# New transfer costs, key order and pair rule in the planner of an eight-core attention kernel, and three rows less in its key tile

## The chip, the cores and the metric

One Trainium2 chip, eight cores. Each core runs the same program on two of the sixteen batches, and the cores do not talk to each other. The time is that of the slowest core, in microseconds of the device; lower is better. The engines are named PE (TensorE), DVE (VectorE), ACT (ScalarE), POOL (GpSimd) and SP (SyncE). Each takes its instructions strictly in program order and waits for the others at semaphores. Transfers are issued by SP, ACT or POOL.

## The reference

A decoder of several sublayers: `x` (256 rows of 128 per batch) attends to itself and to a context of 1601 rows of 128, and a linear attention over the context ends it. All softmax attentions have 16 heads of 8 dimensions. Cut to what matters:

```
x = L0(ctx, x)    # self attention, norm, cross attention to ctx, norm, feed-forward, norm
x = L1(x, ctx)    # norm, causal self attention, norm, cross attention, norm, feed-forward
x = L2(x, ctx, mask)   # cross attention with a mask on the keys, norm
x = L3(x, ctx)    # phi = elu: attn = phi(q) (phi(k)^T v) / (phi(q) . sum phi(k)); norm
attention: softmax(q k^T / sqrt(8) (masked)) v, per head, then @ wo + bo
```

## The kernel before

A job `(p, b)` is sublayer p (0 self, 1 cross, 2 causal self, 3 cross, 4 masked cross) for batch b of the core; the text writes job 4.1 for p = 4, b = 1. The two batches run interleaved.

One attention job goes through these tasks. `qproj` projects the queries (PE) and ACT copies them out of a bank (L1243, L1244); `qsplit` splits them into three bf16 parts on DVE; `qr` (four quads of four heads) picks the parts into rows of `qx` by matmuls (L1046) and ACT copies. A cross job needs its context first: `load_ctx` brings the transposed context into `ctx_n`, `kproj` projects it in four chunks of 400 columns (L1062, copies by ACT L1271, L1279), `ksplit` splits each chunk on POOL (L886, L891, L888), `kstore` writes three parts to DRAM (L857), and `kspread` reads them back into the rows of `kx`, two transfers of 1.2 MB (L1562). `vproj` makes the values (L1067).

The scores' maxima are taken first, from score matmuls of their own: task `mx` computes 128 queries by 512 keys for two heads, one into each of two banks (L1085), and DVE reduces each bank (L1378). `nm` and `mt` turn the maxima into three rows of `qx`. Then `st` computes scores with the maximum already taken off (L1006), ACT exponentiates them (L1199), `pv` multiplies by the values (L1024), and `qc` copies the sums. `tsu`, `tat`, `op`, `ln`, `nl`, `f0`, `f1`, `ff`, `tX`, `tT` close a job. The last attention needs the context in its natural layout: `load_ctxn` (SP), then phi by `phik1` (POOL L1630), `phik2` (ACT L1308), `phik3` (DVE), and `kv` (PE L1161).

Three PSUM banks (`WORK_BANKS`), the ring, serve `mx` and nearly all other small matmuls; `mx` needs two of them.

A row of `kx` and `qx` per half: rows 0 to 2 hold the maxima (in `qx`) against ones (in `kx`), rows 3 to 5 ones against a mask, 6 to 53 the parts of one head. The task `clear` (SP, L952) writes rows 0 to 5 of the first cross job's `kx`, for both halves and both batches, from constants in `hid`.

The order is written by `make_plan`, a list scheduler that runs when the program is built. Each task has stages in `stages(t)`: engine and duration, with "dma" for the part in which no engine is held. It keeps the time at which each engine is free and the time at which each of the three banks comes free (`ring`), takes the tasks that can start within `NEARLY` = 0.32 us of the soonest one, and of these the one with the lowest `urgency`. `HOP` = 0.2 us lies between stages and tasks. Some ranks: maxima 1.5, `mt` 1, scores and values 5, most others 0; self attention is 2 lower and the first batch 0.5 lower. Some dependencies stand only in the planner (`clear` on `load_x`, `load_rest` on `kspread`): on the chip the engine then waits only for the semaphores that the code names. Each engine walks through the list `PLAN` and runs its part of every task, so the list is the program order of PE, ACT, DVE, POOL and SP alike.

Of the kernel before, what the change touches and what calls it, by code (L numbers as in the profile page):

```python
# [28 lines left out]
B = B_ALL // CORES  # L29
# [27 lines left out]
PART_ROWS = 6  # L57
ALL_ROWS = PART_ROWS + HEAD_ROWS

# [89 lines left out]
HOP = 0.2  # L149
NEARLY = 0.32  # L150
# [4 lines left out]
def stages(t):  # L155
# [5 lines left out]
    if name == "clear":  # L161
        return [("sp", 2 * DMA_ISSUE), ("dma", 5.0 if cross else DMA_LATENCY)]
    if name == "load_ctx":
        return [("act", 2 * DMA_ISSUE), ("dma", 7.0)] if j == FIRST_CROSS else [("sp", DMA_ISSUE), ("dma", 5.0)]
    if name == "load_rest":
        return [("sp", 3 * DMA_ISSUE), ("dma", 10.0)]
    if name == "load_soon":
        return [("sp", 5 * DMA_ISSUE), ("dma", 4.0)]
    if name == "load_mask":
        return [("sp", DMA_ISSUE), ("dma", DMA_LATENCY)]  # L170
    if name == "load_ctxn":
        return [("sp", 1.3), ("dma", 5.0)]
    if name == "qproj":
        return [("pe", 0.5), ("act", 0.6)]
    if name == "kproj":
        return [("pe", 0.7 if cross else 0.5), ("act", 0.9 if cross else 0.6)]
    if name == "vproj":
        return [("pe", 0.85), ("dve" if j.p in (0, 1) else "act", 0.6)]
    if name == "qsplit":
        return [("dve", 1.8)]  # L180
    if name == "ksplit":
        return [("pool", 1.45 if t[2] in ("part0", "part1") else 0.9)] if cross else [("dve", 0.4)]
    if name == "kstore":
        return [("pool", 1.0), ("dma", 4.0)]
    if name == "kspread":
        return [("pool", 1.4), ("dma", 12.0)]
    if name == "qr":
        return [("pe", 0.75), ("act", 0.62)]
    if name == "kr":
        return [("pe", 0.75), ("dve", 0.7)]  # L190
    if name == "mx":
        return [("pe", 0.7 if j.p == CAUSAL else 0.26), ("dve", 1.28)]
    if name == "mxt":
        return [("pe", 0.15), ("dve", 0.78)]
    if name == "nm":
        return [("dve", 0.25 if cross else 0.02), ("pool", 1.7)]
    if name == "mt":
        return [("pe", 0.5), ("act", 1.2)]
    if name == "st":
        return [("pe", 0.7 if j.p == CAUSAL else 0.28), ("act", 0.99)]  # L200
    if name == "pv":
        return [("pe", 0.46 if t[3] == "tail" else 0.92)]
    if name == "qc":
        return [("act", 0.35)]
# [43 lines left out]
LATER = 1  # L248

LATER1 = 0  # L250

# [13 lines left out]
def urgency(t):  # L265
    name, j = t[0], t[1]
    later = (LATER if j == Job(0, 1) else 0) + (LATER1 if j == Job(1, 1) else 0)
    if name in ("kproj", "vproj") and (kind(j) == SELF or j.p == 1):
# [65 lines left out]
def make_plan():  # L334
    plan, done, waiting = [], {}, {}
    free = {e: 0.0 for e in ("pe", "act", "dve", "pool", "sp")}
# [45 lines left out]
    for j in jobs:  # L382
# [6 lines left out]
        if j.p == FIRST_CROSS.p:  # L389
            add("clear", j, after=[("load_x", Job(0, B - 1))])  # L390
# [35 lines left out]
    def ready_time(t):  # L426
# [4 lines left out]
        for n in range(len(work_fills(t))):  # L431

            time = max(time, ring[n] - n * stages(t)[0][1] / 2)
# [1265 lines left out]
```

## Time and profile before

| what | us |
|---|---|
| median of 3 runs | 781.22 |
| lowest and highest | 774.96, 782.77 |
| the profiled execution, its own time | 775.63 |
| its span, slowest core (core 0) | 773.8 |
| spans of all cores | 761.9 to 773.8 |
| busy in it: PE, DVE, ACT, POOL | 645.2, 527.1, 478.5, 164.0 |

The span runs from the first instruction to the last of the slowest core; all timeline numbers are from the span's start. The granted clock is a share of TensorE's full 2.4 GHz: 1.00 is that level and 0.50 is 1.2 GHz; a window in which both occur shows a mean. Busy sums say how long an engine had an instruction in work, not that it worked at its peak.

### The profile page before, as it was taken

Reading aid. Unit: us, or ns where it says so; the run is one execution under the profiler, and the core shown is the slowest. Engines: PE = TensorE matmul, PEld = TensorE weight load, DVE = VectorE, ACT = ScalarE, POOL = GpSimd, SP = SyncE. Lnnn points to the kernel's source line nnn. Section 1 sums busy time; section 2 is a strip of 40 time slices with the busy share of each in tenths; the row PEclk is TensorE's granted clock in tenths of the full one; section 3 lists DMA queues with packets and bytes.
Section 4 is the critical chain, followed back from the end, with each engine's and each line's share of the span. In section 5 each row is a group of like instructions: output and inputs, shape, how many; then the busy total and the mean of one; then the engine's idle time right before and its main releaser. Section 6 shows DMA issues by size and latency. Waiting matters only on the chain.

```text
span 773.8 us, 15941 instructions; the slowest of 8 cores (761.9 to 773.8 us)
## 1 busy us (share of the span) xinstructions
PE 645.2 (83%) x6316; PEld 293.4 (38%) x6316; DVE 527.1 (68%) x1007; ACT 478.5 (62%) x639; POOL 164.0 (21%) x343
## 2 busy tenths in 40 slices
PE   4697779999989998897999893888995989989882
PEld 3353523333434334453533341333352543333321
DVE  5566368888866785858678672478973478888804
ACT  2377524788758477673777674376874637767670
POOL 2154410633125100101002521450022200000000
PEclk9899955999998999987999997898998878997885
DMA  5124999004743000280001039330084100000000
GB/s 102 41 66 127 140 292 135 2 3 129 95 77 129 1 3 1 42 130 2 1 2 44 1 128 154 67 129 2 1 110 69 44 1 2 1 3 8 2 1 7
DMA packets 12672, 44.33 MB, mean 57 GB/s; under 512 B 1218, under 2 KB 6340, under 8 KB 12470
## 3 DMA queue, kind: packets, MB, share of 16 engines
q0 software_dynamic: 5440, 29.84, 20.1%
q1 hardware_dynamic: 6872, 12.53, 6.8%
q8 instruction: 50, 0.82, 0.5%
q10 hardware_dynamic: 288, 0.95, 0.4%
q14 instruction: 22, 0.18, 0.1%
HBM read 27.67 MB, written 15.04 MB: 55 GB/s over the span
## 4 chain that ended last, share of the span: by engine, by line
PE 59%; DVE 13%; ACT 10%; DMA 10%; issue 5%; POOL 1%; ACTq 0%; SPq 0%; POOLq 0%; DVEq 0%
PE out_bank L1024 20%; PE work L1085 11%; PE score L1006 9%; DVE part_max L1378 8%; PE work L1046 5%; DMA ctx_n<-in_ctxT_dram 5%; ACT probs L1199 4%; DMA kx<-k_parts 3%; ACT qx L1218 2%; PE work L1067 2%; PE work L1062 2%; DMA ctx_n<-in_ctx_dram 2%; ACT qx L1254 2%; PE work L1099 1%; PE work L1161 1%
## 5 line engine op out<-in xcount | busy, mean ns | idle before, releaser
L1378 DVE TENSOR_REDUCE part_max<-work 128x1 f32<-128x512 f32 x576 | 364.3, 683 | 97.7 <-PE work L1085 94.8
L1199 ACT ACTIVATE probs<-score 128x1024 f32<-128x1024 f32 (+1 forms) x344 | 334.5, 1023 | 78.8 <-PE score L1006 69.6
L1085 PE MATMUL work<-kx,qx 54*128 54x512 bf16 (+2 forms) x896 | 191.4, 353 | 41.0 <-DVE part_max L1378 18.6
L1024 PE MATMUL out_bank<-probs,vx 128*9 128x256 f32 (+1 forms) x2752 | 193.4, 396 | 5.0 <-ACT probs L1199 4.3
L1006 PE MATMUL score<-qx,kx 54*128 54x256 bf16 (+1 forms) x1376 | 140.7, 289 | 9.5 <-ACT probs L1199 6.8
L1085 PEld LDWEIGHTS work<-kx,qx 54*128 54x128 bf16 x896 | 52.1, 95 | 176.0 <-issue 87.0
L1024 PEld LDWEIGHTS out_bank<-probs,vx 128*9 128x9 f32 (+1 forms) x2752 | 59.0, 91 | 87.3 <-issue 49.2
L1006 PEld LDWEIGHTS score<-qx,kx 54*128 54x128 bf16 (+1 forms) x1376 | 63.6, 100 | 67.9 <-ACT probs L1199 28.3
L1218 ACT CAST qx<-work 3x512 bf16<-3x512 f32 x80 | 46.0, 575 | 45.3 <-PE work L1113 44.0
L1603 POOL CAST max_part<-neg_max 128x8 bf16<-128x8 f32 x40 | 8.1, 202 | 286.8 <-DVE neg_max L1388 222.5
L1046 PE MATMUL work<-q_part,pick_q 128*128 128x256 bf16 x240 | 42.1, 326 | 13.5 <-DVE q_part L1397 5.6
L1381 DVE TENSOR_REDUCE neg_max<-work 128x2 f32<-128x512 f32 x64 | 41.5, 688 | 16.9 <-PE work L1085 15.1
L1254 ACT ACTIVATE qx<-work,ones_q 128x512 bf16<-128x512 f32 x40 | 27.5, 687 | 37.3 <-PE work L1046 36.5
L1046 PEld LDWEIGHTS work<-q_part,pick_q 128*128 128x128 bf16 x240 | 24.7, 113 | 29.6 <-issue 9.4
L1617 POOL TENSOR_SCALAR var_eps<-mean_var 128x2 f32<-128x2 f32 x16 | 3.6, 223 | 147.9 <-DVE mean_var L1458 147.9
L886 POOL TENSOR_TENSOR k_full<-k_full,k_part 128x400 f32<-128x400 f32 (+1 forms) x24 | 22.8, 952 | 33.0 <-ACT k_part L1279 32.5
L1062 PE MATMUL work<-ctx_n,w_rest 128*128 128x400 f32 (+1 forms) x32 | 17.3, 626 | 14.6 <-DMA ctx_n<-in_ctxT_dram 13.7
L1372 DVE TENSOR_REDUCE part_max<-work 128x4 f32<-128x260 f32 x48 | 18.3, 423 | 10.8 <-PE work L1085 9.5
L1406 DVE TENSOR_SCALAR kx<-work,ones_k 128x512 bf16<-128x512 f32 x16 | 12.0, 749 | 17.4 <-PE work L1046 17.4
L1271 ACT ACTIVATE k_full<-work 128x400 f32<-128x400 f32 (+2 forms) x18 | 8.9, 492 | 22.7 <-PE work L1062 22.2
L1113 PE MATMUL work<-ident_bf,max_part 128*3 128x128 bf16 x320 | 17.4, 235 | 5.5 <-DVE part_max L1378 2.3
L888 POOL TENSOR_TENSOR k_part<-k_full,k_part 128x400 bf16<-128x400 f32 (+1 forms) x24 | 21.4, 894 | 0.8
(144 smaller groups left out, 535.4 us busy)
## 6 DMA issues: line engine op xcount, KB each, us to landing
kx<-k_parts POOLq DMA_DIRECT2D x12, 1200.8 KB, 18.0
k_parts<-k_part POOLq DMA_DIRECT2D x6, 1200.8 KB, 7.5
k_parts<-k_part POOLq DMA_DIRECT2D x6, 800.5 KB, 5.0
ctx_n<-in_ctxT_dram SPq DMA_DIRECT2D x5, 800.5 KB, 9.4
k_parts<-k_part POOLq DMA_DIRECT2D x6, 400.2 KB, 5.6
w_rest<-in_w_rest_dram SPq DMA_DIRECT2D x2, 930.0 KB, 18.5
phi<-in_mask_dram SPq DMA_DIRECT2D x2, 800.5 KB, 15.3
ctx_n<-in_ctx_dram SPq DMA_DIRECT2D x2, 768.0 KB
```

The source lines that it names most:

```text
L886: ops.tensor_tensor(f, f, part[:, 0, :], ALU.subtract).then_inc(split.sem, 1)
L888: ops.tensor_tensor(part[:, 2, :], f, part[:, 1, :], ALU.subtract).then_inc(split.sem, 1)
L1006: last = nc.tensor.matmul(score[n % 2][0:m, a, x, :], kx[k, j.b][half, pr, 128 * tl:128 * tl + m], qx[j.b][half, pr, :], start=j.p != CAUS ...
L1024: last = nc.tensor.matmul(out_bank[HEAD_SUMS * h4:HEAD_SUMS * h4 + VW, :], vx[k, j.b][0:m, tl, 4 * quad + h4, :], probs[0:m, slot, a, pair ...
L1046: last = nc.tensor.matmul(banks[0][:, SQ * x:SQ * x + SQ], pick[:, 2 * quad + x, c, :, :], src[:, c, :], start=c == 0, stop=c == 2)
L1062: nc.tensor.matmul(banks[0][:, 0:n], wk[j.p], src[:, at:at + n], start=True, stop=True).then_inc(full[0], 1)
L1085: return nc.tensor.matmul(o_, qx[j.b][half, pair, 128 * i:128 * i + 128], kx[k, j.b][half, pair, at:at + n], start=j.p != CAUSAL, stop=sto ...
L1199: nc.scalar.activation(probs[0:m, n % PROB_SLOTS, :, :, :], score[n % 2][0:m], ACT.Exp).then_inc(probs_ready.sem, 1)
L1218: nc.scalar.copy(qx[j.b][HALF * a:HALF * a + 3, 2 * quad:2 * quad + 2, :], bank[HALF * a:HALF * a + 3, :].rearrange("p (h n) -> p h n", h= ...
L1254: nc.scalar.activation(qx[j.b][:, 2 * quad:2 * quad + 2, :].rearrange("p h n -> p (h n)"), bank[:], ACT.Identity, bias=ones_q[:, 0:1]).the ...
L1378: nc.vector.tensor_reduce(part_max[:, slot - 2, h4, i, c:c + 1], s[:], AX_X, ALU.max).then_inc(free, 1)
L1381: nc.vector.tensor_reduce(neg_max[:, slot, :, h4:h4 + 1], s[:].rearrange("q (i n) -> q i n", i=QT), AX_X, ALU.max, negate=True).then_inc(f ...
```

## The change

In the planner: a resource "bus" that one transfer holds at a time, with a duration for each large transfer, and a fixed latency after it; other durations for most tasks; rank -4 for the key projections of the first cross job (`KEYS_FIRST`); `LATER`, which had put the tasks of job 0.1 one rank back, is 0; `clear` is planned after the first context load. A pair of maxima may be planned when its first bank is free and its second is `BANK_APART` = 0.1 us from free (before: half of the task's PE time, 0.13 for wide pairs), and PE is held in the plan until the second bank is free. In the tile: the mask rows move behind the head rows (51 to 53), matmuls of the jobs without a mask contract over 51 rows, and `clear` writes three rows per half instead of six, from constants that take one memset less.

```diff
-PART_ROWS = 6
-ALL_ROWS = PART_ROWS + HEAD_ROWS
+MAX_ROWS = 3
+MASK_ROW = MAX_ROWS + HEAD_ROWS
+ALL_ROWS = MASK_ROW + 3
...
     if name == "clear":
-        return [("sp", 2 * DMA_ISSUE), ("dma", 5.0 if cross else DMA_LATENCY)]
+        return [("sp", 2 * DMA_ISSUE), ("bus", 6.0), ("dma", DMA_LATENCY)]
     if name == "load_ctx":
-        return [("act", 2 * DMA_ISSUE), ("dma", 7.0)] if j == FIRST_CROSS else [("sp", DMA_ISSUE), ("dma", 5.0)]
+        return [("act" if j == FIRST_CROSS else "sp", 2 * DMA_ISSUE), ("bus", 5.5), ("dma", DMA_LATENCY)]
     if name == "load_rest":
-        return [("sp", 3 * DMA_ISSUE), ("dma", 10.0)]
+        return [("sp", 3 * DMA_ISSUE), ("bus", 14.0), ("dma", DMA_LATENCY)]
     if name == "load_soon":
-        return [("sp", 5 * DMA_ISSUE), ("dma", 4.0)]
+        return [("sp", 5 * DMA_ISSUE), ("bus", 3.0), ("dma", DMA_LATENCY)]
     if name == "load_mask":
         return [("sp", DMA_ISSUE), ("dma", DMA_LATENCY)]
     if name == "load_ctxn":
-        return [("sp", 1.3), ("dma", 5.0)]
+        return [("sp", 1.3), ("bus", 5.5), ("dma", DMA_LATENCY)]
     if name == "qproj":
-        return [("pe", 0.5), ("act", 0.6)]
+        return [("pe", 0.6), ("act", 0.9)]
     if name == "kproj":
-        return [("pe", 0.7 if cross else 0.5), ("act", 0.9 if cross else 0.6)]
+        return [("pe", 0.9 if cross else 0.6), ("act", 1.1 if cross else 0.9)]
     if name == "vproj":
-        return [("pe", 0.85), ("dve" if j.p in (0, 1) else "act", 0.6)]
+        return [("pe", 1.1), ("dve" if j.p in (0, 1) else "act", 0.65)]
     if name == "qsplit":
-        return [("dve", 1.8)]
+        return [("dve", 1.35)]
     if name == "ksplit":
-        return [("pool", 1.45 if t[2] in ("part0", "part1") else 0.9)] if cross else [("dve", 0.4)]
+        return [("pool", 1.45 if t[2] in ("part0", "part1") else 0.9)] if cross else [("dve", 0.5)]
     if name == "kstore":
-        return [("pool", 1.0), ("dma", 4.0)]
+        return [("pool", 0.8), ("bus", (6.5, 4.5, 2.5)[t[2]]), ("dma", DMA_LATENCY)]
     if name == "kspread":
-        return [("pool", 1.4), ("dma", 12.0)]
+        return [("pool", 1.4), ("bus", 14.0), ("dma", DMA_LATENCY)]
     if name == "qr":
-        return [("pe", 0.75), ("act", 0.62)]
+        return [("pe", 0.8), ("act", 0.7)]
     if name == "kr":
-        return [("pe", 0.75), ("dve", 0.7)]
+        return [("pe", 0.8), ("dve", 0.76)]
     if name == "mx":
-        return [("pe", 0.7 if j.p == CAUSAL else 0.26), ("dve", 1.28)]
+        return [("pe", 0.8 if j.p == CAUSAL else MX_PE), ("dve", 1.3)]
     if name == "mxt":
-        return [("pe", 0.15), ("dve", 0.78)]
+        return [("pe", 0.3), ("dve", 0.78)]
     if name == "nm":
-        return [("dve", 0.25 if cross else 0.02), ("pool", 1.7)]
+        return [("dve", 0.25 if cross else 0.02), ("pool", 1.4)]
...
-        return [("pe", 0.7 if j.p == CAUSAL else 0.28), ("act", 0.99)]
+        return [("pe", 0.7 if j.p == CAUSAL else 0.36), ("act", 0.98)]
-        return [("pe", 0.46 if t[3] == "tail" else 0.92)]
+        return [("pe", 0.6 if t[3] == "tail" else 1.05)]
...
-LATER = 1
+LATER = 0
...
+MX_PE = 0.26
+KEYS_FIRST = -4
+BANK_APART = 0.1
...
+    if name == "kproj" and j == FIRST_CROSS:
+        return KEYS_FIRST
...
-    free = {e: 0.0 for e in ("pe", "act", "dve", "pool", "sp")}
+    free = {e: 0.0 for e in ("pe", "act", "dve", "pool", "sp", "bus")}
...
         if j.p == FIRST_CROSS.p:
-            add("clear", j, after=[("load_x", Job(0, B - 1))])
+            add("clear", j, after=[("load_ctx", FIRST_CROSS)])
...
-            time = max(time, ring[n] - n * stages(t)[0][1] / 2)
+            time = max(time, ring[n] - n * BANK_APART)
...
             if e != "dma":
                 time = max(time, free[e])
+                if n == 0 and len(work_fills(t)) == 2:
+                    dur += max(0.0, ring[1] - time)
                 free[e] = time + dur
             time += dur
...
                     wait_apart(sp, setup_dve, N_CONST)
                     for a in range(2):
-                        sp.dma_start(kx[k, j.b][HALF * a:HALF * a + PART_ROWS, :, :],
-                                     const_bf[:, 0:SK].unsqueeze(1).to_broadcast([PART_ROWS, NPAIR, SK])).then_inc(keys_set[j.b], 16)
+                        sp.dma_start(kx[k, j.b][HALF * a:HALF * a + MAX_ROWS, :, :],
+                                     const_bf[:, 0:SK].unsqueeze(1).to_broadcast([MAX_ROWS, NPAIR, SK])).then_inc(keys_set[j.b], 16)
...
+                    rows = ALL_ROWS if masked(j) else MASK_ROW
...
                         m = tile_rows(tl) if k == CROSS else 128
                         for a in range(2):
-                            half = slice(HALF * a, HALF * a + ALL_ROWS)
+                            half = slice(HALF * a, HALF * a + rows)
...
-            step(nc.vector.memset(const_rows, 0.0))
-            dve.wait_ge(setup_dve, done[0])
-            step(nc.vector.memset(const_rows[0:3, :], TWO_ONES))
+            step(nc.vector.memset(const_rows, TWO_ONES))
...
-                    at = PART_ROWS + DK * r
+                    at = MAX_ROWS + DK * r
                     step(nc.vector.tensor_copy(pick[:, :, c, :, at:at + DK], by_pair))
-            for ones, at in ((ones_q, 3), (ones_k, 0)):
+            for ones, at in ((ones_q, MASK_ROW), (ones_k, 0)):
...
-                        nc.gpsimd.dma_start(kx[k, b][HALF * a + PART_ROWS:HALF * a + ALL_ROWS, :, :], by_head(kp_d[k, b], a))\
+                        nc.gpsimd.dma_start(kx[k, b][HALF * a + MAX_ROWS:HALF * a + MASK_ROW, :, :], by_head(kp_d[k, b], a))\
...
-                            nc.gpsimd.dma_start(kx[k, b][HALF * a + 3:HALF * a + PART_ROWS, :, :],
+                            nc.gpsimd.dma_start(kx[k, b][HALF * a + MASK_ROW:HALF * a + ALL_ROWS, :, :],
```

## Rows read from the trace of the kernel before

**Rows 1.** Page, parts 1 and 5: TensorE's sum; VectorE's wide maxima.

```profile
PE 645.2 (83%) x6316; PEld 293.4 (38%) x6316; DVE 527.1 (68%) x1007; ACT 478.5 (62%) x639; POOL 164.0 (21%) x343
...
L1378 DVE TENSOR_REDUCE part_max<-work 128x1 f32<-128x512 f32 x576 | 364.3, 683 | 97.7 <-PE work L1085 94.8
```

**Rows 2.** Windows of 20 us: busy time by engine, granted clock, DMA share, GB/s.

```profile
80.00:100.00 20.00, 13.46 (x92) 8.89 (x88) 9.56 (x24) 8.18 (x15) 8.49 (x12) 0.87 1.00 160
100.00:120.00 20.00, 15.61 (x54) 5.55 (x54) 13.90 (x26) 3.96 (x7) 1.29 (x2) 0.50 1.01 275
...
460.00:480.00 20.00, 10.62 (x98) 5.42 (x97) 9.03 (x19) 12.00 (x18) 3.46 (x6) 0.84 0.74 117
480.00:500.00 20.00, 14.54 (x122) 6.53 (x122) 6.00 (x11) 6.29 (x10) 6.32 (x8) 0.74 0.52 97
...
540.00:560.00 20.00, 18.38 (x234) 7.14 (x235) 18.43 (x34) 16.43 (x19) 0.81 (x4) 1.00 0.00 1
```

**Rows 3.** Sums of waits: engine, line waited for, total us, times, longest us.

```profile
PEld work L1085 <- DVE part_max L1378: 57.3, 118, 1.9
...
PE work L1085 <- DVE part_max L1378: 18.6, 51, 1.6
...
PE work L1062 <- DMA ctx_n<-in_ctxT_dram: 17.2, 2, 13.7
...
PE work L1085 <- ACTq L1246: 8.4, 2, 8.0
```

**Rows 4.** The chain that ended last, its longest DMA pieces: start, us, what.

```profile
9.78 14.96 DMA ctx_n<-in_ctxT_dram
...
73.64 22.44 DMA kx<-k_parts
...
464.91 20.42 DMA ctx_n<-in_ctxT_dram
...
576.84 14.45 DMA ctx_n<-in_ctx_dram
```

**Rows 5.** Timeline, 0 to 50 us: start, us, engine, line, idle before and its releaser.

```profile
2.18 0.91 DVE L1325 MEMSET hid<- 3x1024 f32 x1 [0.27 <-DVE hid L1323]
...
3.19 9.50 SPq L952 DMA_DIRECT2D kx<-hid  x4
...
9.78 3.03 ACTq L1202 DMA_DIRECT2D ctx_n<-in_ctxT_dram  x1
...
24.87 0.91 PE L1062 MATMUL work<-ctx_n,w_next 128*128 128x400 f32 x2 [3.48 <-DMA ctx_n<-in_ctxT_dram]
...
41.14 0.84 PE L1062 MATMUL work<-ctx_n,w_next 128*128 128x400 f32 x2
```

**Rows 6.** Windows of 2 us, columns as in rows 2.

```profile
8.00:10.00 2.00, 1.16 (x3) 0.35 (x2) 1.76 (x10) 0.84 (x2) 0.00 (x0) 1.00 0.37 45
```

**Rows 7.** Timelines of POOL (first two) and PE, 60 to 135 us.

```profile
64.13 0.59 POOL L857 DMA_DIRECT2D k_parts<-k_part  x1 [0.32 <-issue]
...
72.90 1.38 POOL L1562 DMA_DIRECT2D kx<-k_parts  x2
...
81.93 0.81 PE L1046 MATMUL work<-q_part,pick_q 128*128 128x256 bf16 x6 [0.90 <-DVE q_part L1397]
...
96.17 0.59 PE L1085 MATMUL work<-kx,qx 54*128 54x512 bf16 x3 [2.56 <-DMA kx<-k_parts]
```

**Rows 8.** Timeline of POOL, 440 to 640 us: the last two key spreads.

```profile
464.06 1.39 POOL L1562 DMA_DIRECT2D kx<-k_parts  x2
...
563.05 1.30 POOL L1562 DMA_DIRECT2D kx<-k_parts  x2 [0.44 <-issue]
```

**Rows 9.** Timeline of all engines, 585 to 610 us.

```profile
591.49 4.42 POOL L1630 TENSOR_SCALAR phi<-ctx_n 128x1664 f32<-128x1664 f32 x1 [15.76 <-DVE neg_max L1388]
...
595.95 1.59 ACT L1308 ACTIVATE phi<-phi 128x1664 f32<-128x1664 f32 x1 [6.74 <-POOL phi L1630]
...
597.44 0.37 ACT L1243 ACTIVATE q_full<-work 128x256 f32<-128x256 f32 x1
```

More of the change, by code:

```diff
@@ L199, in stages @@
     if name == "st":
-        return [("pe", 0.7 if j.p == CAUSAL else 0.28), ("act", 0.99)]
+        return [("pe", 0.7 if j.p == CAUSAL else 0.36), ("act", 0.98)]
     if name == "pv":
-        return [("pe", 0.46 if t[3] == "tail" else 0.92)]
+        return [("pe", 0.6 if t[3] == "tail" else 1.05)]
     if name == "qc":
-        return [("act", 0.35)]
+        return [("act", 0.37)]
     if name in ("tsu0", "tsu1"):
@@ L712, in build @@
         ctx_t = ctx_n[:].rearrange("p c d -> p (c d)")[:, 0:SK]
-        const_rows = hid[0:PART_ROWS, :, :].rearrange("p c n -> p (c n)")
+        const_rows = hid[0:MAX_ROWS, :, :].rearrange("p c n -> p (c n)")
         const_bf = const_rows.bitcast(BF16)
@@ L846, in build @@
         N_SETUP_POOL = 17
-        N_CONST = 2
+        N_CONST = 1
         N_SETUP_DVE = N_CONST + 2 + 2 * len(K_PART) + 2
@@ L1081, in _ @@
                                     pe.wait_ge(keys_set[j.b], 2 * 16)
+                    rows = ALL_ROWS if masked(j) else MASK_ROW
                     def max_scores(o_, pair, a, i, at, n, stop=True):
-                        half = slice(HALF * a, HALF * a + ALL_ROWS)
+                        half = slice(HALF * a, HALF * a + rows)
                         return nc.tensor.matmul(o_, qx[j.b][half, pair, 128 * i:128 * i + 128], kx[k, j.b][half, pair, at:at + n],
```

## The prediction

> **What bounds the kernel now.** I read four views, in this order: the busy sums of the page, the 20 us windows, the sums of waits, and the chain that ended last with the timeline around its DMA pieces.
>
> TensorE is busy for 645 of 773.8 us [rows 1]. Windows tell what that average hides. Where nothing is missing, as at 540 to 560, TensorE and VectorE are both busy for 18.4 of 20 us [rows 2]: there two engines are full at once, and no order of the work can win much. Three other stretches are thin: 80 to 120, 460 to 500 and, by the waits, around 590. In 460 to 480 TensorE does 10.6 of 20 us and in 480 to 500 VectorE does 6.0 [rows 2]. Such stretches cost twice, because the granted clock in them is lower: 0.74 in 480 to 500, and 0.50 in all of 100 to 120, which is the 1.2 GHz level, after the thin 80 to 100 [rows 2].
>
> The sums of waits name two of these holes. TensorE stood 17.2 us for a landing of ctx_n, once for 13.7, and 8.0 us in one piece for an ACT instruction of L1246, which gives a bank back after the query projection [rows 3]. The chain that ended last runs through four DMAs, of 15.0, 22.4, 20.4 and 14.5 us [rows 4]. These are what a planner with wrong transfer times produces: TensorE, ACT and POOL take the tasks strictly in the order of the plan, so a task planned for a landing that comes late stops all that is behind it. The old plan lets a context land 0.65 + 5 us after its issue begins, and a key spread 1.4 + 12; the chip took 20.4 and (from 72.90 to 96.08) 23.2 [rows 4, 7].
>
> **The change part by part.** Only the rows of the key tile are changed in the arithmetic; the rest is the order in which PLAN lists the same tasks. No instruction of the main loop is added or removed, so the sum consists of holes closed, one by one.
>
> *Hole at 472 to 485 (second masked context).* The POOL queue issues the key spread of job 4.0 at 464.06 and SP the context of job 4.1 at 464.91 [rows 4, 8]; they share the DMA engines and the context lands 20.4 us later. TensorE reaches the projection planned for it 13.7 us too early [rows 3]. The new plan has one bus: the spread holds it for 14 us after its 1.4 us of issue, and the context follows with 5.5 and 2.1, which with the hops is 23.4 us after the spread begins. The trace has 485.33 - 464.06 = 21.3. So the new estimate is at last longer than what the chip does, and the wait should vanish. What fills the time is there: scores, values and maxima of job 3.1 stand right behind in TensorE's queue. The projection lands no earlier, but its keys are not used until their spread is issued at 563.05 [rows 8], so 80 us of other work cover it. Bounds: 8 (part of the fill is starved by the next wait, the masks, which ride the same bus) to 16 (13.7 and what the lower clock behind it costs). I take 13, near the row.
>
> *Hole at 590 (natural context for the last attention).* Here the transfer issued at 576.84 landed 14.45 us later [rows 4]; the old plan gave 6.5. In the new one SP's 1.3, the bus (held until 15.6 us after the spread of 563.05 began [rows 8]), 5.5 and 2.1 come to 9.6 after issue. That is 3.1 us later than before and still 4.9 short. But the 8.0 us of TensorE were spent because ACT had the exponential of phi (595.95) ahead of the query copy (597.44) [rows 9], and 3.1 us are enough to swap these two in the plan. The split of the next maxima still queues behind phi's 4.4 us on POOL [rows 9]. Bounds 0 and 8; I take 5.
>
> *Start: keys first, then 80 to 120.* Chunk 0 of the first cross keys is projected at 24.87, chunk 1 only at 41.14 [rows 5]. With rank -4 chunks 1 to 3 follow chunk 0 at once, some 14 us earlier. The store of the last part (64.13) and the spread behind it (72.90, landing 96.1) move by as much: landing near 82 [rows 7]. The queries of the same job begin at 81.93, and the first wide maximum at 96.17 [rows 7]. After the change the keys no longer come last; the queries do, with a copy and a bank to wait for. That frees at most 96.2 - 83.5 = 12.7 us. Against it: the four projections, their ACT copies and the POOL splits now stand ahead of the first job's self attention, on TensorE, ACT and POOL. They ran inside that attention before, too, so most of it is no new delay. Bounds 0 and 13, I take 9.
>
> *The clears and the context load.* On the chip SP issues the clears as before, right behind the second x, since the dependency on the load stands only in the plan; they begin about 1 us sooner (one memset of 0.91 us less [rows 5]) and move 3 rows instead of 6. The old four take SP 9.5 us, and the context issued at 9.78 lands 15.0 us later [rows 4, 5]; TensorE waits 3.48 for it [rows 5]. If half the bytes take half the time, some 4 us are won there and the 3.48 go. But the 16 engines are busy for a mean of 0.37 in the window at 8 us, while the clears run [rows 6], which is six of sixteen: these transfers seem to use one engine per row. Then half the rows use half the engines, for as long as before. I take nothing here, and 0 to 4 as bounds; as keys first asks for the landing sooner, the 3.48 may grow by 1 or 2, which is inside the bounds of the start.
> The Trainium skill says the same (page "DMA: Bandwidth & Descriptors", section "Why a DMA increments its semaphore by 16 and not by 1"): a transfer is spread over the largest number of engines up to 16 that divides its slowest dimension, here 6 and then 3. By that page the clears keep their time; by bytes alone the sum would be 3.5 us lower. The share of 0.37 agrees with the page.
>
> *Pairs of maxima.* A wide pair was planned when its second bank was at most 0.13 us from free, now 0.10, and TensorE is charged the rest. There are 576 reduces, 288 pairs [rows 1]; now they wait (57.3 + 18.6) / 288 = 0.26 us each for a bank at TensorE [rows 3]. A shift of 0.03 over 288 pairs is 9 us if all of it were on TensorE's path and nothing else could run; but the reduces are what sets the pace then, so I take 0, with -5 to +5.
>
> *The other costs, LATER, row order.* Matmuls contract over 51 rows instead of 54 outside the masked jobs, with the same columns: 0. With the new costs a cross quad holds TensorE for 16.7 us in the plan (12 pairs at up to 0.36, tails and transposes 0.8, 13 scores at 0.36, values 6 x 1.05 + 0.6) instead of 13.4, and VectorE for 16.6. The window at 540 with its two equal sums [rows 2] says that this is right. Everything is reordered by it; in full stretches I expect no sign, +-6.
>
> Sum: 13 + 5 + 9 = 27 us less. The profiled run took 775.6 us, 1.8 more than its span; that gives 748.6. It lies at the low end of the three runs (774.96 to 782.77, median 781.22), 0.7% under the median; I give half of that back for the next median: **751 us**.
>
> **The rivals.** (1) *The holes move.* What is late next stops the queue instead: masks behind the second masked context, queries and self attention at the start. Only half the sum comes, 13 us: 765. For it: POOL and ACT also stand in plan order, and the estimate at 590 is still short. Against it: the hole at 472 is the largest and its new estimate exceeds the trace. (2) *It does not do what it says:* the transfers are issued by the same waits as before, the plan only renames their times, and the gains in the holes are eaten by a worse order elsewhere: 777. (3) *Slower: the maxima block TensorE.* With TensorE full in the plan, most tasks become ready at the same time and rank decides; maxima (1.5) then go ahead of scores and values (5) and stand at a bank while ACT starves. The place is every cross quad, the price 288 pairs times the extra wait; from 27 / 288 = 0.094 us per pair on all gains are gone, at 0.15 more (43 us) the result is 794, 13 us above today's median. Against it: the allowance was made smaller, not larger, and reduces of 683 ns [rows 1] match the planned 1.3 per pair.
>
> **How the numbers follow.** Forecast 0.52 (738 to 763), rival 1 0.24, rival 2 0.14, rival 3 0.10. A measurement of this kernel tells about 1% from no change, 7.8 us. All of the forecast and most of rival 1 (765, +-8) lie under 773.4: 0.76 faster. Rival 2 and the rest make 0.14 the same; 0.10 slower. For 8 in 10 the range starts at 738 (all upper bounds, 16 + 8 + 13 + 4 = 41 less than 775.6, and the half of the 0.7%) and reaches to 778, which leaves out rival 3 and little else.
>
> **What the next profile would show.** The first hole: no wait of 10 us or more of L1062 for ctx_n, and a granted clock near 1.0 where 0.74 stood. The second: ACT copies the query before the exponential of phi. The start: the four key projections together, the first spread landing near 82 or before, the first wide maximum at 82 to 87, and less than 20 us at half clock behind it. The clears: SP's issue time stays near 9.5 us. The maxima: the wait per pair between 0.2 and 0.3 us. I am wrong if TensorE stands for another transfer as long, if the queries of the first cross job come 10 us later, or if the wait per pair passes 0.35.

## The result and the profile after

| | us |
|---|---|
| changed kernel, median of 4 runs | 729.89 (728.49 to 731.85) |
| kernel before, median of 4 runs | 780.86 (774.96 to 782.77) |
| ratio, 95% interval | 0.937 (0.930 to 0.943) |
| forecast | 751 (738 to 778) |

The change is faster, by 51 us where the forecast had 30, and the time lies under its range. The sign and most marks in the trace came as foretold. One term of the sum failed, the new order outside the two named holes; it had been put at 0.

The page and the waits of the changed kernel come first (answers to [rows 1, 3]). Busy times have hardly moved, except TensorE's, 11 us less for the same 6316 matmuls, at a mean granted clock of 0.918 instead of 0.888 on the core shown; the span went from 773.8 to 727.0.

```profile
PE 634.1 (87%) x6316; PEld 290.5 (40%) x6316; DVE 525.9 (72%) x1006; ACT 478.2 (66%) x639; POOL 166.3 (23%) x343
...
L1389 DVE TENSOR_REDUCE part_max<-work 128x1 f32<-128x512 f32 x576 | 363.6, 683 | 86.0 <-PE work L1098 80.2
```

```profile
PEld work L1098 <- DVE part_max L1389: 57.1, 133, 1.2
...
PE work L1098 <- DVE part_max L1389: 11.6, 40, 0.9
...
PE work L1073 <- DMA ctx_n<-in_ctxT_dram: 3.2, 2, 2.7
```

The wait for a context has gone from 17.2 us to 3.2, and the 8.0 us behind L1246 have no successor. A pair of maxima waits (57.1 + 11.6) / 288 = 0.24 us for a bank, before 0.26.

The windows of 20 us (answer to [rows 2]): in 460 to 480 TensorE does 17.1 us instead of 10.6, in 480 to 500 the clock is 0.97 instead of 0.74. Behind the start, 100 to 120 is no longer all at half clock.

```profile
80.00:100.00 20.00, 14.27 (x91) 7.91 (x90) 14.34 (x33) 5.70 (x10) 2.21 (x4) 0.84 0.97 235
100.00:120.00 20.00, 14.43 (x73) 6.05 (x73) 14.94 (x28) 5.36 (x10) 2.10 (x6) 0.67 0.83 155
120.00:140.00 20.00, 18.57 (x206) 7.27 (x205) 16.75 (x30) 15.72 (x19) 6.70 (x7) 0.84 0.19 27
...
460.00:480.00 20.00, 17.14 (x162) 9.30 (x152) 11.76 (x23) 12.21 (x22) 1.27 (x4) 1.00 1.02 144
480.00:500.00 20.00, 18.56 (x197) 6.97 (x196) 16.18 (x28) 14.26 (x19) 13.38 (x21) 0.97 0.12 49
```

In the chain that ended last two long transfers are left of four (answer to [rows 4]). The second masked context now takes 10.2 us, not 20.4: SP issues it 16 us behind the key spread, since SP waits for the last value projection of job 4.0, which now runs at 470.79 and ran at 463.57 before.

```profile
8.10 12.74 DMA ctx_n<-in_ctxT_dram
471.99 10.22 DMA ctx_n<-in_ctxT_dram
```

The timeline of the changed kernel (answers to [rows 5, 7 to 9]): clears, the four key projections of the first cross job side by side, the first spread and the first wide maximum, the two last spreads, and around the last attention the query copy of ACT ahead of the exponential of phi.

```profile
2.67 8.85 SPq L962 DMA_DIRECT2D kx<-hid  x4
...
20.98 1.67 PE L1073 MATMUL work<-ctx_n,w_next 128*128 128x400 f32 x2 [2.66 <-DMA ctx_n<-in_ctxT_dram]
...
27.92 0.94 PE L1073 MATMUL work<-ctx_n,w_next 128*128 128x401 f32 x2 [0.71 <-ACTq L1294]
...
58.23 1.30 POOL L1573 DMA_DIRECT2D kx<-k_parts  x2 [0.38 <-issue]
...
85.72 0.39 PE L1098 MATMUL work<-kx,qx 51*128 51x512 bf16 x2
...
455.95 1.35 POOL L1573 DMA_DIRECT2D kx<-k_parts  x2
...
482.35 0.91 PE L1073 MATMUL work<-ctx_n,w_rest 128*128 128x400 f32 x2 [0.50 <-DMA ctx_n<-in_ctxT_dram]
...
533.21 1.30 POOL L1573 DMA_DIRECT2D kx<-k_parts  x2 [2.71 <-PE score L1017]
...
558.92 0.38 ACT L1256 ACTIVATE q_full<-work 128x256 f32<-128x256 f32 x1 [0.31 <-PE work L1046]
...
577.32 1.58 ACT L1321 ACTIVATE phi<-phi 128x1664 f32<-128x1664 f32 x1
```

From one spread to the next the gain can be placed. The fifth spread is issued 8 us earlier than before, the sixth 30 us, the end comes 47 us earlier. So most of it, 39 us, is won behind 456 us, around the two late transfers, and that is twice what these two waits were priced at.

### The profile page after: what moved, and what is told of

It is laid out like the page before. It is cut to its first block, busy times and chain, and to the rows that moved or that the text cites. A ratio compares the mean times of both kernels' runs of the same rounds, so it can differ in the third digit from the quotient of the medians.

```text
span 727.0 us, 15940 instructions; the slowest of 8 cores (719.2 to 727.0 us)
## 1 busy us (share of the span) xinstructions
PE 634.1 (87%) x6316; PEld 290.5 (40%) x6316; DVE 525.9 (72%) x1006; ACT 478.2 (66%) x639; POOL 166.3 (23%) x343
## 4 chain that ended last, share of the span: by engine, by line
PE 54%; DVE 25%; ACT 10%; issue 5%; DMA 4%; POOL 1%; ACTq 0%; POOLq 0%; DVEq 0%; SPq 0%
DVE part_max L1389 18%; PE out_bank L1035 16%; PE work L1098 10%; PE score L1017 7%; PE work L1057 5%; ACT probs L1212 4%; DMA ctx_n<-in_ctxT_dram 3%; ACT qx L1231 3%; PE work L1078 2%; PE work L1073 2%; PE work L1112 1%; PE work L1133 1%; PE work L1126 1%; PE work L1167 1%; PE work L1174 1%
## 5 line engine op out<-in xcount | busy, mean ns | idle before, releaser
L1098 PE MATMUL work<-kx,qx 51*128 51x512 bf16 (+4 forms) x896 | 196.5, 347 | 25.0 <-DVE part_max L1389 11.6
L1035 PE MATMUL out_bank<-probs,vx 128*9 128x256 f32 (+1 forms) x2752 | 191.3, 395 | 3.4 <-ACT probs L1212 2.8
L1017 PE MATMUL score<-qx,kx 51*128 51x256 bf16 (+3 forms) x1376 | 137.4, 288 | 8.0 <-ACT probs L1212 5.1
L1098 PEld LDWEIGHTS work<-kx,qx 51*128 51x128 bf16 (+1 forms) x896 | 54.9, 95 | 157.8 <-issue 70.2
L1017 PEld LDWEIGHTS score<-qx,kx 51*128 51x128 bf16 (+3 forms) x1376 | 63.1, 99 | 65.2 <-issue 22.4
L1057 PE MATMUL work<-q_part,pick_q 128*128 128x256 bf16 x240 | 39.4, 312 | 15.1 <-DVE q_part L1408 9.6
L1440 DVE RECIPROCAL recip<-work 128x16 f32<-128x16 f32 x20 | 5.0, 252 | 25.4 <-PE work L1133 25.1
L1226 ACT COPY quad_out<-out_bank 128x256 f32<-128x256 f32 x28 | 10.4, 371 | 14.3 <-PE out_bank L1035 12.8
```

The lines of the kernel that those rows point to most:

```text
L1017: last = nc.tensor.matmul(score[n % 2][0:m, a, x, :], kx[k, j.b][half, pr, 128 * tl:128 * tl + m], qx[j.b][half, pr, :], start=j.p != CAUS ...
L1035: last = nc.tensor.matmul(out_bank[HEAD_SUMS * h4:HEAD_SUMS * h4 + VW, :], vx[k, j.b][0:m, tl, 4 * quad + h4, :], probs[0:m, slot, a, pair ...
L1057: last = nc.tensor.matmul(banks[0][:, SQ * x:SQ * x + SQ], pick[:, 2 * quad + x, c, :, :], src[:, c, :], start=c == 0, stop=c == 2)
L1098: return nc.tensor.matmul(o_, qx[j.b][half, pair, 128 * i:128 * i + 128], kx[k, j.b][half, pair, at:at + n], start=j.p != CAUSAL, stop=sto ...
```

## The experiments

A *stretch* below runs from one job's closing to the next, read in the timeline as VectorE's reciprocal of a job's sums (L1440). Stretch A goes from the closing of job 3.0 to that of 3.1 and holds the hole at 472; stretch B from there to that of 4.0 and holds the one at 590; C to that of 4.1. All ratios are to the kernel before, timed beside the run on the same chip.

**The holes, closed by hand.** On the old plan, tasks are moved after planning:

```diff
+def put_later(plan, names, job, n):
+    at = {t: i + (n + 0.5 if t[0] in names and t[1] == job else 0) for i, t in enumerate(plan)}
+    return sorted(plan, key=at.get)
# e1: LATER = 0, and in urgency(): kproj of FIRST_CROSS returns -4; nothing moved
# e2
+PLAN = put_later(PLAN, ("kproj", "ksplit", "kstore"), Job(4, 1), 55)
# e3
+for b in range(B):
+    PLAN = put_later(PLAN, ("phik1", "phik2", "phik3", "kv") + (("load_ctxn",) if b == 1 else ()), Job(4, b), 20)
# e4: all three
```

e1: 

> The kernel before with only two entries of its planner changed: the key projections of the first cross job get rank -4, and LATER is 0. From the second masked context on its plan lists the same tasks in the same order as the kernel before. Theory (three separate places): the start wins 8 us and keeps it, ratio 0.990, with the first wide maximum near 86 instead of 96. Rival (what is won at the start is waited away again at the late transfers): ratio 1.00.

e2: 

> The kernel before with its plan as it was, and after planning only the projections, splits and stores of the keys of job 4.1 put 55 places later in the list (some 14 us). Theory (the first hole is worth its whole slowdown): 16 to 20 us less, ratio 0.976, no wait of 10 us for ctx_n, and TensorE near 17 of 20 us in 460 to 480. Rival (the hole moves: the next stage starves because the keys, the masks or POOL come later): less than 5 us, ratio 0.995 or more.

e3: 

> The kernel before with its plan as it was, and after planning only the sums of the last attention (phi on POOL, ACT and VectorE, its matmul, and the second natural context) put 20 places later, so that ACT copies the query of job 4.1 before it takes the exponential of phi. The natural context is issued as before, 14 us behind the spread, and should still land some 14 us later. Theory A (the order of ACT alone makes the hole): 8 to 15 us less, ratio 0.986. Theory B (the late landing itself counts, and something else stands for it): under 4 us, ratio 0.997.

e4: 

> The three edits before this one together, on the plan of the kernel before: keys first at the start, keys of job 4.1 55 places later, sums of the last attention 20 places later. Theory (three separate places carry the gain): the sum of the three, 34 us less, ratio 0.956; what is still missing to the changed kernel (ratio 0.937), some 15 us, is then the new order in the rest. Rival (the new durations in the plan carry the gain, the holes are compensated): less than 15 us, ratio 0.98 or more.

Measured: e1 1.005 (1.002 to 1.008), e2 0.984 (0.978 to 0.989), e3 0.990 (0.986 to 0.993), e4 0.978 (0.973 to 0.983). Of 780 us that is +4, -12.6, -8 and -17, about the sum of the three, and half of the 34 that e4 expected. The two waits that the forecast named are worth what it gave for them, 13 and 5, or a little more. In e2 the wait for the late context is down to 3.8 us, and stretch A went from 110 to 99 us.

Keys first alone is a loss. Its spread is issued at 59.83, 13 us earlier than [rows 7] had it, but the first wide maximum begins at 97.78: the query projection of that job comes at 91.12 (in the changed kernel at 78.77), in the order of a plan that puts the landing elsewhere. This is the forecast's first rival, in its place.

**One part out of the changed planner.** e5 sets all transfer entries of `stages` back and drops the bus; e6 sets the compute durations back; e7 the pair rule (`n * stages(t)[0][1] / 2`, no charge on PE); e8 drops `KEYS_FIRST` and sets `LATER = 1`.

e5: 

> The changed kernel with the transfer entries of its planner set back (fixed times for loads, stores, spreads and clears, no bus, clears not behind the context); new compute durations, pair rule, keys first and row order stay. So far: the holes put right by hand gave 12 and 8 us, the start alone none, of 51. Theory (the bus carries the gain, with what stands behind it): over 30 us are lost, ratio to before 0.975 or more, with a wait of 10 us for ctx_n. Rival (the compute durations carry it): the plan moves the keys of job 4.1 behind the landing anyway, ratio 0.945.

e6: 

> The changed kernel with the old compute durations in its planner (scores 0.28, values 0.92, value projections 0.85, key projections 0.7 on TensorE and so on); the bus, the pair rule, keys first and row order stay. Theory (the bus carries the gain): ratio 0.945. Rival (the durations carry what the holes don't, some 30 us): ratio 0.97 or more, with TensorE waiting more for banks in the full stretches.

e7: 

> The changed kernel with the old rule for the second bank of a pair of maxima (planned at most half a reduction before it is free, 0.65 us, and TensorE charged nothing for the wait); all else stays. By the forecast the rule is worth 0, at most 5 us: ratio 0.937 to 0.944. Rival (the charge on TensorE is what makes the plan true to the chip): 10 to 25 us are lost, ratio 0.95 to 0.97, with the wait per pair above 0.24 us.

e8: 

> The changed kernel without the rank -4 of the first cross keys and with LATER 1; all else stays. In the plan of the kernel before the same two entries gave nothing. If the start is worth what the trace of the changed kernel shows: 8 us are lost, ratio 0.947. If it is worth nothing here either: ratio 0.937.

Measured: e5 0.979 (0.972 to 0.986), e6 0.995 (0.991 to 0.998), e7 0.959 (0.953 to 0.965), e8 0.976 (0.970 to 0.981), against 0.937 with everything. Each removal loses 17 to 45 us, 126 in sum, where there are only 51 to lose; and keys first, worth nothing alone, costs 31 when it is taken out. These are no prices of parts; e15 below bears on that. The expectation of e7 is wrong in one figure: the old rule lets the second bank be half of the PE time from free, 0.13 us for a wide pair, not 0.65. Its mark came: with the old rule a pair waits (69.6 + 12.9) / 288 = 0.29 us for a bank.

**The new order, piece by piece.** Both lists hold the same 1380 tasks, so one can follow the new order up to a task and the old one for all that is left. The changed kernel gets its list so:

```diff
 PLAN = make_plan()
+ORDER = [...]   # new list up to a key spread, then the rest as the old list has it
+PLAN = [PLAN[n] for n in ORDER]
```

e9: 

> The changed kernel (three rows, one memset, everything but the planner's list) with its list of tasks put into the order of the kernel before, written out as numbers. Both lists hold the same 1380 tasks. Theory (only the order counts): ratio 1.00, within 0.005. Rival (the smaller clears and 51 rows are worth something by themselves): 4 us less, ratio 0.995 or under.

e10: 

> The changed kernel with a list that follows the new order up to and with the key spread of job 1.1 (181 tasks, some 106 us) and the order of the kernel before in all that is left. Theory (the gain lies in places, and the start is one): 7 to 10 us less than with the old order, ratio 0.990. Rival (what is won at the start is waited away later, as with keys first alone): ratio 1.00.

e11: 

> The changed kernel with the new order up to and with the key spread of job 4.0 (884 tasks, some 456 us), the order of the kernel before in what is left, so with both of its late transfers still ahead. Theory: the middle adds 0 to 3 us to the start, ratio 0.986. Rival (the fuller durations win little by little everywhere): 20 us less than the old order, ratio 0.975.

e12: 

> The changed kernel with the new order up to and with the key spread of job 4.1 (1051 tasks, some 533 us), the order of the kernel before in what is left: the first late transfer is cured, the second not. Theory (by the two traces the first hole is worth 16 to 20 us): ratio 0.963, and the last stretch, new in the changed kernel alone, is worth the remaining 0.026 (20 us), of which the swap by hand gave 8. Rival (the last stretch was late only because of what came before): ratio 0.945.

| new order up to | ratio | adds, of 780 us |
|---|---|---|
| nothing (e9) | 0.999 (0.996 to 1.002) | -1 |
| 2nd spread, 106 us (e10) | 0.993 (0.990 to 0.996) | -5 |
| 5th spread, 456 us (e11) | 0.991 (0.988 to 0.994) | -2 |
| 6th spread, 533 us (e12) | 0.960 (0.954 to 0.965) | -25 |
| the end (changed kernel) | 0.937 (0.930 to 0.943) | -18 |

This is the account of the 51 us. It adds up because each row is the step from the row before. Each ratio is good to some 3 to 5 us, and the last row was timed on another chip, beside its own runs of the kernel before. That the changed kernel with the old order loses everything again (e9) shows that the gain is the order alone: rows and clears are worth nothing that can be measured. The start is worth 5, the middle nothing clear of noise, A 25 and B with C 18. The last two are twice what closing the named wait by hand gave (12.6 and 8). At the three joints the lists have done the same work but for 2, 4 and 2 tasks. In e11 the wait in A is 17.6 us instead of 13.3 and A takes 113.4, so some 3 of the 25 belong to that joint; by lengths, A is 21 us shorter than with the old order and B 15.5.

The windows of stretches A and B show it (columns as in [rows 2]), first with the old order (e9, whose line numbers are shifted by the list of numbers), then in the changed kernel. The recorded instructions are nearly the same in number (in A, TensorE 906 and 894, ACT 88 and 88). In A TensorE is without work for 110.0 - 87.0 = 23.0 us with the old order and for 6.3 with the new, and its busy time falls by 4.6 more, while the mean clock goes from 0.89 to 0.96. In B it is 16.2 and 6.9 us, and 6.2 of busy time, 0.86 to 0.93.

```profile
461.50:571.50 110.00, 87.03 (x906) 38.03 (x906) 73.44 (x133) 67.67 (x88) 26.95 (x50) 0.89 0.32 70
571.50:680.50 109.00, 92.76 (x935) 45.79 (x934) 72.98 (x132) 67.65 (x86) 12.94 (x20) 0.86 0.24 36
```

```profile
447.60:536.30 88.70, 82.39 (x894) 37.55 (x895) 69.59 (x127) 66.99 (x88) 26.74 (x49) 0.96 0.39 85
536.30:629.80 93.50, 86.59 (x919) 43.32 (x919) 70.39 (x127) 66.60 (x85) 13.25 (x20) 0.93 0.25 43
```

The kernels with one hole closed by hand stand between the two, stretch A of e2 first, then B of e3:

```profile
463.60:562.60 99.00, 89.32 (x905) 38.60 (x905) 73.15 (x132) 67.65 (x88) 26.86 (x50) 0.91 0.35 78
```

```profile
572.00:674.60 102.60, 90.79 (x935) 42.68 (x934) 72.66 (x132) 67.86 (x86) 13.18 (x20) 0.90 0.25 38
```

From there to the changed kernel A loses 10.3 us, of which 3.4 are idle time and 6.9 busy time of TensorE, with the clock going from 0.91 to 0.96; B loses 9.1, of which 4.9 are idle and 4.2 busy, 0.90 to 0.93. So over half of what the new order wins beyond the two holes is busy time, at a higher clock; how much of that the clock makes, and how much the 1 to 2% fewer recorded instructions, isn't separated.

The wait of 13 us was only one of several pauses. ACT's timeline in e9 has, behind the wait for the late context (first line), a second pause without exponentials from 501 to 514, in which ACT copies four quads of queries, idle for 1 us ahead of each, and takes up the exponentials only behind them.

```profile
491.79 0.50 ACT L1346 ACTIVATE k_full<-work 128x400 f32<-128x400 f32 x1 [13.44 <-PE work L1135]
...
506.21 0.69 ACT L1329 ACTIVATE qx<-work,ones_q 128x512 bf16<-128x512 f32 x1 [0.99 <-PE work L1119]
...
511.17 0.69 ACT L1329 ACTIVATE qx<-work,ones_q 128x512 bf16<-128x512 f32 x1 [0.97 <-PE work L1119]
...
514.45 3.77 ACT L1274 ACTIVATE probs<-score 128x1024 f32<-128x1024 f32 x4 [0.18 <-PE score L1079]
```

e13 tried this pause: e2 with one line more.

```diff
+PLAN = put_later(PLAN, ("qproj", "qsplit", "qr"), Job(4, 0), 25)
```

e13: 

> The kernel before, its plan as it was, with the keys of job 4.1 put 55 places later (which alone gave ratio 0.984) and now also the query projection, split and rows of job 4.0 put 25 places later, so that the maxima of the second quad of job 3.1 and their transposes come ahead of them, as they do in the new list. Theory (exps starve in that stretch because the queries of the next job stand ahead of the maxima that the next quad of scores needs): 5 to 12 us more are won, ratio 0.972, with ACT idle less between 487 and 499. Rival (the place doesn't matter, the new list wins by something else): ratio 0.984.

Measured 0.989 (0.984 to 0.994), e2 had 0.984: no gain. The pause is shorter by 2 us (12 to 10), stretch A is not (99.0 and 100.3). That theory falls: the second half of A's gain isn't the place of these tasks alone.

**One part alone on the old planner.** e14 has the new compute durations only, e16 the bus and the transfers only.

e14: 

> The kernel before with only the new compute durations in its planner; transfers, pair rule, start as before. Its list has the last stretch almost as in the changed kernel (maxima of the second quad, then queries, phi 30 places later), but the keys of job 4.1 stand ten places earlier than before, at the second masked context that is still late. Theory (durations cure the last stretch, the bus the one before): 12 to 20 us less, all of it after the sixth spread, ratio 0.978. Rival (each part is worth nothing alone): ratio 0.995 or more.

e16: 

> The kernel before with only the transfers of its planner changed (the bus, the loads, stores and spreads on it, clears behind the context); compute durations, pair rule and start as before. In its list the second masked context now stands ahead of the key spread of job 4.0 instead of behind it, and the query of job 4.1 ahead of phi's exponential. Theory (the bus cures the stretch of the second masked context): no wait of 10 us for ctx_n, that stretch 98 us instead of 110, ratio 0.98. Rival (without the durations the bus is worth nothing, as the start was): ratio 0.995 or more.

Measured: e14 0.969 (0.965 to 0.973), more than expected, e16 0.982 (0.977 to 0.987), as expected, though its stretch A took 103 us and not 98. The stretches, in us:

| kernel | to closing of 3.0 | A | B | C |
|---|---|---|---|---|
| old order (e9) | 461.5 | 110.0 | 109.0 | 78.8 |
| hole A by hand (e2) | 463.6 | 99.0 | 107.2 | 78.6 |
| hole B by hand (e3) | 461.8 | 110.2 | 102.6 | 78.9 |
| bus alone (e16) | 463.4 | 103.3 | 100.1 | 78.8 |
| durations alone (e14) | 473.1 | 98.0 | 91.3 | 72.4 |
| changed kernel | 447.6 | 88.7 | 93.5 | 78.2 |
| without bus (e5) | 470.2 | 102.0 | 95.7 | 71.9 |
| without durations (e6) | 477.9 | 94.4 | 101.2 | 78.6 |
| without pair rule (e7) | 478.9 | 85.5 | 90.6 | 72.1 |
| without keys first (e8) | 455.7 | 114.7 | 93.6 | 77.5 |
| durations 1% shorter (e15) | 477.0 | 88.6 | 90.3 | 74.2 |

Each row is one profile. Five profiles whose lists are the same up to the fifth spread (changed kernel, e11, e12, e17, e18) have 447.6 to 455.5 there, so differences of 8 us in the first column say nothing. A and B are steadier: the profiles with the old order of both (before, e1, e9, e10) have 109.8 to 110.3 and 109.0 to 109.4.

Column B goes with the durations: 90 to 96 in all six kernels that have them in the whole list, 100 to 109 in the five others. Column A is 85 to 89 in three of the four kernels with bus and durations (in e8 the hole stayed open, with a wait of 10.1 us), and 94 to 103 with one of them. In the windows of e14, B is short because TensorE idles 5.7 us and has a clock of 0.96:

```profile
473.10:571.10 98.00, 88.75 (x932) 39.83 (x931) 80.69 (x146) 69.22 (x90) 27.70 (x54) 0.97 0.37 85
571.10:662.40 91.30, 85.59 (x926) 42.13 (x924) 72.44 (x131) 66.62 (x86) 13.24 (x20) 0.96 0.27 44
```

The waits of TensorE for the transposed context show that the bus alone, like the hand, closes the hole of A. With the old order (e9), hole A by hand (e2) and the bus alone (e16):

```profile
PE work L1135 <- DMA ctx_n<-in_ctxT_dram: 15.9, 2, 13.3
```

```profile
PE work L1069 <- DMA ctx_n<-in_ctxT_dram: 3.8, 1, 3.8
```

```profile
PE work L1062 <- DMA ctx_n<-in_ctxT_dram: 3.6, 1, 3.6
```

Without the bus (e5) it is 27.1 us, 13.4 at most; with the durations alone (e14) 10.8, 5.6 at most.

**A change without an idea.** e15 multiplies all compute durations of the new planner by 0.99:

```diff
         for n, (e, dur) in enumerate(stages(t)):
+            dur = dur if e in ("dma", "bus", "sp") else dur * 0.99
```

e15: 

> The changed kernel with every compute duration in its planner one per cent shorter, transfers as they are: a change without an idea, which still moves 801 of the 1380 tasks. Theory (the parts carry the gain): the list keeps its cures, ratio 0.937 to 0.95. Rival (the time is that of one list well drawn, and taking out any part loses 20 to 45 us because any other list does): ratio 0.96 or more.

Measured 0.965 (0.962 to 0.968): 22 us slower than the changed kernel. So a list that is merely another one can lose more than e7 (17) and two thirds of e5 and e8 (33 and 31), and what e5 to e8 lost can't be read as the worth of the part. One such list was tried. The table says where it loses. A, B and C of e15 are no longer than in the changed kernel; it loses 29 us in the first part, more than the 8 by which that column scatters. There it shows a pause of ACT that no entry of the planner was changed for. Windows of e15:

```profile
320.00:340.00 20.00, 15.51 (x68) 9.75 (x66) 9.68 (x21) 5.49 (x12) 0.95 (x2) 0.69 0.83 124
340.00:360.00 20.00, 13.85 (x43) 5.11 (x42) 16.11 (x41) 2.75 (x7) 2.74 (x8) 0.50 0.00 0
```

and of the changed kernel:

```profile
320.00:340.00 20.00, 17.86 (x153) 10.80 (x151) 15.51 (x38) 13.00 (x20) 1.75 (x7) 1.00 1.01 156
340.00:360.00 20.00, 17.21 (x186) 9.65 (x183) 15.16 (x35) 12.49 (x20) 2.66 (x8) 1.00 0.02 6
```

In both a key spread is on its way. In the changed kernel one batch closes its job at 279 and the other at 321, and each fills the other's thin phase. In e15 they close at 303 and 317: the spread waits for the scores of the closing job, as the timeline of its POOL has it,

```profile
313.29 1.35 POOL L1574 DMA_DIRECT2D kx<-k_parts  x2 [3.13 <-PE score L1018]
```

and until it has landed and the first maxima behind it are taken neither batch has an exponential to give. ACT takes none for 52 us, from 314 to 365, and the clock is 0.50 in 340 to 360. The two closings and ACT's longest pause without exponentials between 290 and 400 us, over the lists: changed 42 apart, 9; e8 51, 11; e5 49, 15; e9 38, 22; e14 36, 25; e6 23, 41; e15 14, 52; e7 12.5, 58. This goes in step, but no run moved the closings alone, so it is read from the traces and not shown.

**A faster list.** A and B of e7 are shorter than in the changed kernel, its beginning is not. So the new beginning was joined to e7's order behind the fifth and, later, behind the sixth spread.

e17: 

> The changed kernel with its own list up to the fifth spread (job 4.0) and from there the order of the run without the pair rule, in which the two late stretches took 85.5 and 90.6 us instead of 88.7 and 93.5, and the last attention 72.1 instead of 78.2 us. Theory (a stretch's time is that of its own order): 6 to 12 us less than the changed kernel, ratio 0.925. Rival (its late stretches were short because it had done more maxima by then): ratio 0.937 or more.

e18: 

> The changed kernel with its own list up to the sixth spread (job 4.1) and from there the order of the run without the pair rule; at that joint both lists have done the same 1051 tasks. Theory (a stretch's time belongs to its own order): the last two stretches take 91 and 72 to 75 us instead of 93.5 and 78.2, 5 to 9 us less than the changed kernel, ratio 0.928. Rival (they were short because of how far the engines had come there): ratio 0.937 or more.

Measured: e17 0.945 (0.942 to 0.948), a median of 736.41; e18 0.929 (0.925 to 0.932), 723.94 (722.54 to 727.57). At the fifth spread the two lists differed by 3 tasks; stretch A of e17 took 99.2 instead of the 85.5 of e7, 10 more than the changed kernel, and lost more than the 5 that B and C won (91.1 and 75.2). Its trace names the cause that can be seen: the hole is back. The context of job 4.1 is issued 3.6 us behind the key spread, lands 19.0 us later, and TensorE stands for it:

```profile
PE work L1135 <- DMA ctx_n<-in_ctxT_dram: 13.5, 2, 9.2
```

In e7 it was issued 6.9 us ahead of the spread. So the same order in A took another time behind another beginning. At the sixth spread the lists had done the same tasks, and e18 keeps the short last stretches, 91.5 and 72.2 us. Its windows of A and B:

```profile
449.90:539.60 89.70, 85.02 (x894) 38.59 (x895) 69.53 (x127) 67.02 (x88) 26.84 (x49) 0.92 0.42 85
539.60:631.10 91.50, 84.91 (x926) 41.87 (x924) 72.56 (x131) 66.50 (x86) 13.27 (x20) 0.96 0.27 44
```

All six of its runs lie under all four of the changed kernel; the two were not timed side by side.

## Why the prediction missed

*Hole at 472: 13, bounds 8 to 16.* The mechanism is right: no wait of 10 us for ctx_n, clock 0.97 where 0.74 stood, and the wait closed by hand gave 12.6. The landing went otherwise than worked out. The forecast had it at the same time, with 80 us of cover; in the changed kernel the context is issued 16 us behind the spread instead of 1, and lands in half the time.

*Hole at 590: 5, bounds 0 to 8.* The swap on ACT came as foretold (558.92 ahead of 577.32), and by hand it gave 8, the upper bound. Here, too, the transfer is issued later, 30 us behind the spread instead of 14.

*Order in full stretches: "I expect no sign, +-6".* **This step failed.** The term was sized 0 and measured 22: stretches A and B with C gave 25 and 18 us, 22 more than their two holes closed by hand (19 by the lengths of the stretches). The forecast took the window of 540 to 560 [rows 2], in which two engines are full, for the state of everything outside the holes. The whole stretch tells another story: over 110 us TensorE idles 23, of which the named wait is 13, and over the 109 behind it 16. For the clock it allowed some 2 us, in the upper bound of the first hole alone; in A and B TensorE's busy time fell by 4.6 and 6.2 us for nearly the same matmuls, at a clock of 0.96 and 0.93 instead of 0.89 and 0.86. The durations carry much of this: in e14, which has them alone, A is 12 and B 18 us shorter than with the old order. Which entry does it, and by which tasks, stays open; the one place that was tried (e13) was not it.

*Start: 9, bounds 0 to 13.* Measured 5 (e10), within the bounds, and with the marks of the place: projections at 20.98 to 27.92, first wide maximum at 85.72 (the 83.5 of the forecast stands in no row). One mark missed. The half clock behind it lasted longer than foretold: by the mean clocks of the windows I estimate some 26 us of it in 80 to 140, instead of under 20. That keys first needs the rest of the plan to be worth anything (e1: 4 us lost) was a rival there, not a condition, as it should have been.

*Clears and rows: 0.* e9 gives 0.999. SP is busy with the clears for 8.85 us, before 9.50, for half the rows. In the window of 2 us at 8 the DMA share was 0.37 at 45 GB/s with six rows [rows 6]; in e9, which has three, it is 0.19 at 21 GB/s, half of both.

```profile
8.00:10.00 2.00, 0.89 (x3) 0.17 (x1) 1.00 (x4) 0.84 (x2) 1.09 (x3) 1.00 0.19 21
```

By the Trainium skill (page "DMA: Bandwidth & Descriptors", section "Why a DMA increments its semaphore by 16 and not by 1") three rows go to three engines instead of six to six; the two shares, close to 3/16 and 6/16, agree with it.

*Pairs of maxima: 0, -5 to +5.* The wait per pair came at 0.24 us, in the range given. Whether the rule is worth something isn't settled: without it a pair waits 0.29 us and e7 loses 17 us, but only in its first part, and no more than a change without an idea does. Its A, B and C are together the shortest of the table.

The third rival (maxima that block TensorE) had the wait per pair above 0.35 and did not come. The first came in e1, a kernel with one part of the change; the time of the whole change fits neither it nor the second.

## What to carry to other kernels

Price a stretch, not its longest wait: the idle time of the busiest engine over the whole stretch, plus what the clock gives back, is an estimate of what a better order can win. In A and B it covers the gain: the new order left 6 to 7 us of idle time in each. Where a list scheduler writes the program, a part taken out moves tasks all through the list. So compare it with a change that means nothing (here 22 us from one per cent) before its effect is believed, and cut two lists together at a task behind which both have done the same work: that placed the gain, and gave the lowest times of the study (e18). Where the work done differs by a few tasks (e17), a late transfer can come back.

## What was not expected of the hardware

The smaller clears did help the transfer beside them: the first context landed 11.6 us after its issue in e9 and 12.7 in the changed kernel (11.0 to 13.2 in all twelve kernels with three rows), where the eight kernels with six rows have 15.0 to 16.3. It did not show in the time (e9: 0.999). And the same 800 KB of context took 20.05 us when issued 0.85 us behind the key spread (e9) and 10.22 when issued 16 us behind it (changed kernel): issued 15 us later behind the spread, it landed 5 us later.
